# Layer 2's latent attention, scheduled one tile deeper

**Profile.** One profiled execution on the slowest core, in us unless ns is written; L12 is line 12 of the kernel. 1 busy time (PEld: TensorE's weight loads), 2 busy tenths in 40 slices (PEclk: granted clock), 3 DMA queues, 4 the chain that ended last, 5 costly groups with the idle time before them and its releaser, 6 DMA issues. The chain is left out here.

```text
span 2290.0 us, 37243 instructions
## 1 busy us (share of the span) xinstructions
PE 1943.0 (85%) x14872; PEld 1102.4 (48%) x14872; DVE 1680.9 (73%) x3005; ACT 559.3 (24%) x1326; POOL 598.7 (26%) x728
## 2 busy tenths in 40 slices
PE   4488778887788877888775789999999999999876
PEld 3344456444564445644453345555555555555432
DVE  4379754897548975489752688888888888888875
ACT  3122223312232122322221312222222222222221
POOL 0210203102031020310210354444444434443210
PEclk7699977998779987799865899999999999999987
DMA  6447301472014720147103211112121211111100
GB/s 217 147 119 206 101 1 37 126 216 84 1 38 126 213 86 2 38 126 210 35 1 110 84 61 47 47 47 65 29 67 42 62 49 47 47 29 29 33 28 33
DMA packets 134586, 176.57 MB, mean 77 GB/s; under 512 B 46304, under 2 KB 73568, under 8 KB 134288
## 3 DMA queue, kind: packets, MB, share of 16 engines
q1 hardware_dynamic: 134416, 174.20, 25.6%
HBM read 132.09 MB, written 42.07 MB: 76 GB/s over the span
## 5 line engine op out<-in xcount | busy, mean ns | idle before, releaser
L1104 POOL TENSOR_TENSOR early_vare<-early_mv,w_eps 128x1 f32<-128x1 f32 x96 | 30.1, 313 | 834.8 <-DVE early_mv L1168 821.3
L349 PE MATMUL la_ps<-w_xTh,la_wqh 128*128 128x512 bf16 x512 | 196.9, 385 | 17.9 <-DVE la_rot L2104 10.4
L2040 POOL TENSOR_TENSOR la_q<-la_straight,la_rot 128x512 f32<-128x512 f32 x128 | 163.1, 1274 | 162.2 <-DVE la_rot L2104 162.2
L349 PE MATMUL la_ps<-la_woh,la_oTh 128*128 128x512 bf16 x512 | 199.7, 390 | 0.0
L350 PE MATMUL la_ps<-la_wol,la_oTh 128*128 128x512 bf16 x512 | 199.7, 390 | 0.0
L351 PE MATMUL la_ps<-la_woh,la_oTl 128*128 128x512 bf16 x512 | 198.6, 388 | 0.0
L350 PE MATMUL la_ps<-w_xTl,la_wqh 128*128 128x512 bf16 x512 | 195.3, 382 | 0.0
L351 PE MATMUL la_ps<-w_xTh,la_wql 128*128 128x512 bf16 x512 | 195.3, 381 | 0.0
L718 PE MATMUL early_ps<-early_products,w_heads 128*32 128x512 f32 x1024 | 140.7, 676 | 63.7 <-DVE early_products L1319 35.5
L2053 POOL TENSOR_TENSOR la_p<-la_s,la_rec 128x256 f32<-128x256 f32 x128 | 90.0, 704 | 318.8 <-DVE la_rec L2125 318.8
L1986 ACT ACTIVATE la_oTh<-la_ps 128x256 bf16<-128x256 f32 x256 | 84.2, 381 | 304.3 <-PE la_ps L1897 304.3
(11 more groups left out here) (329 smaller groups left out, 4731.1 us busy)
## 6 DMA issues: line engine op xcount, KB each, us to landing
early_vR<-scr_v SPq DMA_DIRECT2D x128, 257.0 KB, 5.1
early_wkv<-wkv SPq DMA_DIRECT2D x32, 512.0 KB, 4.6
la_v<-v SPq DMA_DIRECT2D x64, 256.0 KB, 4.0
k<-early_ctxt SPq DMA_DIRECT2D x32, 256.0 KB, 3.8
v<-early_ctxt SPq DMA_DIRECT2D x64, 128.0 KB, 3.1
scr_p<-early_weights SPq DMA_DIRECT2D x16, 512.0 KB, 2.8
early_pR<-scr_p SPq DMA_DIRECT2D x32, 256.0 KB, 3.7
w_raw_q<-in_Wq SPq DMA_DIRECT2D x8, 1024.0 KB, 7.5
```

The costliest lines, as they stand in the source:

```text
L349: pe.matmul(out, lh[c], rh[c], start=(first and c == 0), stop=False)
L2040: rope_sum.send(pool.tensor_tensor(dst, straight[:, slot, :], rot[:, slot, :], ALU.add))
```

**Starting point.**

- median of three runs: 2288.56 us
- profiled execution, its own time: 2291.78 us
- its span: 2290.0 us
- PE busy: 1943.0 us (85%)
- VectorE (DVE) busy: 1680.9 us (73%)
- ScalarE (ACT) busy: 559.3 us (24%)
- GpSimd (POOL) busy: 598.7 us (26%)
- mean granted TensorE clock: 0.892 of full speed

**Task.**

```python
def _L2_xattn_ref(Q, K, Wq_d, W_qk, Wkv_d, Wv_u):
    E, H = 512, 16
    HD, LQ, LKV = E // H, E // 8, E // 16
    C_q = Q @ Wq_d                                   # 64 columns
    C_kv = K @ Wkv_d                                 # 32 columns
    CqWqk = (C_q @ W_qk).reshape(b, n, H, LKV)
    scores = jnp.einsum('bnhl,bkl->bhnk', CqWqk, C_kv) / jnp.sqrt(LKV)
    attn = jax.nn.softmax(scores, axis=-1)
    V_up = (C_kv @ Wv_u).reshape(b, nkv, H, HD)
    return jnp.einsum('bhnk,bkhd->bnhd', attn, V_up).reshape(b, n, H * HD)
...
    x = x + jnp.tanh(g_xattn[2]) * _L2_xattn_ref(_layernorm(x), ctx_4096, L2_xattn_Wq_d, L2_xattn_W_qk, ...)
    x = x + jnp.tanh(g_ffn[2]) * _L2_ffn_ref(_layernorm(x), L2_ffn_weight, L2_ffn_bias, L2_ffn_gate_w, ...)
```

**Patch.** PE's order becomes: `low(0)`, `up(0)`, `low(1)`, `scores(0)`, and then for each j `up(j+1)`, `low(j+2)`, `turn_weights(j)`, the first half of `scores(j+1)`, `attend(j)`, the second half of `scores(j+1)`. ScalarE and VectorE get matching orders. `low(j)` waits for its own tile's transposed input, where `low(0)` waited for those of all four. The bank plan gives bank 2 in place of bank 4 to the second half of `attend`'s output, and banks 0, 1, 5, 7 to the four transposed inputs. No instruction is added or taken away. In the diff, `up_copies`, `exponentials2` and `weights_copies` are the old ScalarE functions cut in parts, and `spread_keys`, `shift2`, `sums2`, `outputs2` and `add2` those of VectorE.

```diff
--- before.py
+++ after.py
@@ -384,14 +384,16 @@
         for j in range(QUAD):
             plan.append((("hturn", f, j), 2 + j % 2))
     for j in range(QUAD):
-        plan.append((("turn", 4, j), j))
-    for j in range(QUAD + 1):
-        if j < QUAD:
-            plan += [(("low2", j), 2), (("qup2", j), 3), (("vup2", j), 4)]
-            plan += [(("score2", j, 0), 6), (("score2", j, 1), 7)]
-        if j >= 1:
-            plan += [(("prob2", j - 1, 0), 0), (("prob2", j - 1, 1), 1)]
-            plan += [(("out2", j - 1, 0), 5), (("out2", j - 1, 1), 4)]
+        plan.append((("turn", 4, j), (0, 1, 5, 7)[j]))
+    plan += [(("low2", 0), 2), (("qup2", 0), 3), (("vup2", 0), 4), (("low2", 1), 2)]
+    plan += [(("score2", 0, 0), 6), (("score2", 0, 1), 7)]
+    for j in range(QUAD):
+        if j + 1 < QUAD:
+            plan += [(("qup2", j + 1), 3), (("vup2", j + 1), 4)]
+            plan += [(("score2", j + 1, 0), 6), (("score2", j + 1, 1), 7)]
+        if j + 2 < QUAD:
+            plan.append((("low2", j + 2), 2))
+        plan += [(("prob2", j, 0), 0), (("prob2", j, 1), 1), (("out2", j, 0), 5), (("out2", j, 1), 2)]
     for j in range(QUAD):
         plan.append((("turn", 5, j), j))
     for j in range(QUAD):
@@ -789,9 +791,7 @@
                     turn_tile(turn, 4, j)
 
                 def low(j):
-                    if j == 0:
-                        for jj in range(QUAD):
-                            banks.wait_drained(pe, turn, "turn", 4, jj)
+                    banks.wait_drained(pe, turn, "turn", 4, j)
                     banks.wait_free(pe, turn, "low2", j)
                     out = banks.bank("low2", j)
                     three(pe, out[0:64, 0:P], [w["Wqdh"][:, c, :] for c in range(C)],
@@ -817,18 +817,17 @@
                                              start=True, stop=True)
                     banks.fill(last, "vup2", j)
 
-                def scores(j):
+                def scores(j, half):
                     s = j % 2
                     banks.wait_drained(pe, turn, "qup2", j)
-                    for half in range(2):
-                        banks.wait_free(pe, turn, "score2", j, half)
-                        for mm in range(2):
-                            for b in range(2):
-                                last = pe.matmul(
-                                    banks.bank("score2", j, half)[SEQ * b:SEQ * b + SEQ, mm * 256:(mm + 1) * 256],
-                                    qT2[:, s, 2 * half + mm, SEQ * b:SEQ * b + SEQ],
-                                    ckv[:, s, b, :, :].rearrange("p i k -> p (i k)"), start=True, stop=True)
-                        banks.fill(last, "score2", j, half)
+                    banks.wait_free(pe, turn, "score2", j, half)
+                    for mm in range(2):
+                        for b in range(2):
+                            last = pe.matmul(
+                                banks.bank("score2", j, half)[SEQ * b:SEQ * b + SEQ, mm * 256:(mm + 1) * 256],
+                                qT2[:, s, 2 * half + mm, SEQ * b:SEQ * b + SEQ],
+                                ckv[:, s, b, :, :].rearrange("p i k -> p (i k)"), start=True, stop=True)
+                    banks.fill(last, "score2", j, half)
 
                 def turn_weights(j):
                     s = j % 2
@@ -860,17 +859,22 @@
                                 banks.fill(last, "out2", j, half)
 
 
-                for j in range(QUAD + 1):
-                    if j < QUAD:
-                        low(j)
-                    if j >= 1:
-                        turn_weights(j - 1)
-                    if j < QUAD:
-                        up(j)
-                    if j >= 1:
-                        attend(j - 1)
-                    if j < QUAD:
-                        scores(j)
+                low(0)
+                up(0)
+                low(1)
+                scores(0, 0)
+                scores(0, 1)
+                for j in range(QUAD):
+                    if j + 1 < QUAD:
+                        up(j + 1)
+                    if j + 2 < QUAD:
+                        low(j + 2)
+                    turn_weights(j)
+                    if j + 1 < QUAD:
+                        scores(j + 1, 0)
+                    attend(j)
+                    if j + 1 < QUAD:
+                        scores(j + 1, 1)
 
             def ffn2(turn, more):
                 for j in range(QUAD):
@@ -990,7 +994,7 @@
                 banks.wait_filled(act, turn, "low2", j)
                 cq_ready.send(act.activation(cqT[:, s, :], banks.bank("low2", j)[0:64, 0:P], ACT.Copy))
 
-            def attention2_before(turn, j):
+            def up_copies(turn, j):
                 s = j % 2
                 banks.wait_filled(act, turn, "qup2", j)
                 banks.drain(act.activation(qT2[:, s, :, :].rearrange("p m n -> p (m n)"), banks.bank("qup2", j),
@@ -998,12 +1002,15 @@
                 banks.wait_filled(act, turn, "vup2", j)
                 banks.drain(act.activation(v2[:, s, :, :].rearrange("p b n -> p (b n)"), banks.bank("vup2", j),
                                            ACT.Copy), "vup2", j)
+
+            def exponentials2(turn, j):
+                s = j % 2
                 banks.wait_drained(act, turn, "score2", j, 0)
                 banks.wait_drained(act, turn, "score2", j, 1)
                 flat = s2[:, s, :, :].rearrange("p h k -> p (h k)")
                 exp2_ready.send(act.activation(flat, flat, ACT.Exp, scale=float(L2K) ** -0.5))
 
-            def attention2_after(turn, j):
+            def weights_copies(turn, j):
                 for half in range(2):
                     banks.wait_filled(act, turn, "prob2", j, half)
                     banks.drain(act.activation(p2T[:, j % 2, 4 * half:4 * half + 4, :].rearrange("p h n -> p (h n)"),
@@ -1062,13 +1069,18 @@
                 route_exp(turn, 1, e1, R1)
                 hsT_copy(turn, 1)
                 high(turn, 4, 3)
-                for j in range(QUAD + 1):
-                    if j < QUAD:
-                        low2_copy(turn, j)
-                    if j >= 1:
-                        attention2_after(turn, j - 1)
-                    if j < QUAD:
-                        attention2_before(turn, j)
+                low2_copy(turn, 0)
+                up_copies(turn, 0)
+                low2_copy(turn, 1)
+                exponentials2(turn, 0)
+                for j in range(QUAD):
+                    if j + 1 < QUAD:
+                        up_copies(turn, j + 1)
+                    if j + 2 < QUAD:
+                        low2_copy(turn, j + 2)
+                    weights_copies(turn, j)
+                    if j + 1 < QUAD:
+                        exponentials2(turn, j + 1)
                 for j in range(QUAD):
                     banks.wait_filled(act, turn, "turn", 5, j)
                     banks.drain(act.activation(xTf[:, j, :, :].rearrange("p c n -> p (c n)"),
@@ -1390,22 +1402,24 @@
                         ckv[:, s, :, :, :], low_keys.unsqueeze(2).to_broadcast([P, 2, 4, SEQ]),
                         w["quarter"][:, :].unsqueeze(1).unsqueeze(3).to_broadcast([P, 2, 4, SEQ]), ALU.mult), "low2", j)
 
-                def attention2_before(j):
+                def shift2(j, half):
                     s = j % 2
-                    for half in range(2):
-                        heads = slice(8 * half, 8 * half + 8)
-                        banks.wait_filled(dve, turn, "score2", j, half)
-                        scores = banks.bank("score2", j, half).rearrange("p (h k) -> p h k", k=SEQ)
-                        st.link(dve.tensor_reduce(mx2[:, s, heads], scores, AX.X, ALU.max))
-                        banks.drain(dve.tensor_tensor(s2[:, s, heads, :], scores,
-                                                      mx2[:, s, heads].unsqueeze(2).to_broadcast([P, 8, SEQ]),
-                                                      ALU.subtract), "score2", j, half)
-
-                def attention2_after(j):
+                    heads = slice(8 * half, 8 * half + 8)
+                    banks.wait_filled(dve, turn, "score2", j, half)
+                    scores = banks.bank("score2", j, half).rearrange("p (h k) -> p h k", k=SEQ)
+                    st.link(dve.tensor_reduce(mx2[:, s, heads], scores, AX.X, ALU.max))
+                    banks.drain(dve.tensor_tensor(s2[:, s, heads, :], scores,
+                                                  mx2[:, s, heads].unsqueeze(2).to_broadcast([P, 8, SEQ]),
+                                                  ALU.subtract), "score2", j, half)
+
+                def sums2(j):
                     s = j % 2
                     exp2_ready.wait(dve, turn, j)
                     st.link(dve.tensor_reduce(sum2[:, s, :], s2[:, s, :, :], AX.X, ALU.add))
                     st.link(dve.reciprocal(rec2[:, s, :], sum2[:, s, :]))
+
+                def outputs2(j):
+                    s = j % 2
                     for half in range(2):
```

(31 more changed lines are left out.)

**Forecast.** The prediction took PE to set the pace in the attention, with waits in its stream. Taking 42 us off for waits and 4 for the clock gave 2242 us, 2224 to 2259 in 8 cases of 10.

**After the run.** The kernel now needs 2.5% less time.

The changed kernel takes 2234.3 us, the median of four runs (2221.05 to 2237.95), against 2288.98 us in the runs of before. The ratio is 0.9752, with a 95% interval of 0.9728 to 0.9776, so about 57 us are gone by the ratio and 54.7 by the medians. The profiled execution has a span of 2233.9 us, 56.1 us less than before.

A forecast was written before the change was run, and what follows sets the result against it.

The forecast's parts named there:

- waits: PE's waits in layer 2's attention and before `low(0)`: about 46 us in four turns, cut to 42 as some stay.
- the clock: PE's granted clock in the attention: a stream with fewer gaps may keep more of it, 4 us.
- The wait before `attend`: PE's wait for the copy of the values, 0.80 us in a steady tile, three times a turn: to go.
- The wait before `turn_weights` in the last tile of a turn: PE's 3.74 us wait with nothing to put in between: to shrink by about 1 us, the first half being shifted sooner.
- `low(0)`, no longer waiting for all four inputs: Start of a turn's first projection on PE: 1 us sooner by estimate.
- the wait before `turn_weights` in the other three tiles: PE's wait for the exponential, 2.39 us a tile: to go, hidden behind `up(j+1)` and `low(j+2)`.
- The tile of 13.46 us: Tile from 605.31 to 618.77 us, said to hold PE waits of 2.39 us before `turn_weights` and 0.80 before `attend`.
- The prediction's own bound: PE's idle time before the transposes, about 35 us, with 12 waits of 0.80 us before `attend`: 45 us.
- The opposite case: VectorE's `spread_keys(j+2)` waits for ScalarE's late copy; PE waits 3.2 us or more per tile, 2290 us; slower: 0.02.

**Why the range held, and which terms were mis-sized.**

**The main cause.** PE's order in layer 2's attention now has work for the next tiles where it used to wait for the softmax and for the copied values. This pays twice: PE's idle time in the attention falls by 24.3 us (47.0 to 22.7 over four turns), and the same matmuls are done in 22.5 us less (174.4 to 151.9), at a higher granted clock. That the deeper order is the main cause, and not the earlier start of the first projection, is shown by putting that start back: the time is then 2243.78 us, 0.9783 of the kernel before (0.9757 to 0.9809), where the whole change reaches 0.9752.

**The sum came near because two errors offset each other.** The prediction took 42 us off for waits and 4 for the clock, 46 in all, and 54.7 us are gone by the medians. In the profiled execution the waits gave 31.2 us, 11 less than forecast, and PE's busy time in the attention fell by 22.5, 18 more. That the range held is in part luck.

**The waits: right in kind, too large.** The sum had four terms, 46 us before it was cut to 42. The wait before `attend`, 0.80 us in twelve tiles, was to go: 9.6 us forecast, 9.5 measured (13.0 to 3.5). The wait before `turn_weights` in the last tile of a turn was to shrink by 1 us: 4 forecast, 4.3 measured over four turns. `low(0)`, no longer waiting for all four inputs, was to start 1 us sooner: 4 forecast, 6.8 measured (13.0 to 6.2 of waiting); done alone in the old order it brought 12 us (ratio 0.9946), and the surplus came with 10.1 us less busy time in the attention. The term that failed is the wait before `turn_weights` in the other three tiles, priced at 2.39 us each and said to vanish in all three: 28.7 us forecast, 10.6 measured (17.6 to 7.0).

There are two reasons. In the third tile no `low` is left to stand in the gap, and `up` alone (2.2 us) is shorter than the softmax's chain, so 1.75 us stay. And 2.39 us was read in turn 1, where the waits were the longest (1.23, 2.44 and 2.39 us); over the four turns the twelve were 1.47 us on average. The tile of 13.46 us that the prediction described with it was misread too: it said that PE waits 2.39 and 0.80 us in it, but from 605.31 to 618.77 us PE waits 0.80 and 3.74 us, and the 2.39 us lie ahead. The prediction's own bound gave the warning. Its 45 us, all the waits before `turn_weights` and `attend`, held the last tile's, of which it left 2.7 us a turn, so only 34 us of these waits could go.

**The clock: named, and far too small.** The prediction gave it 4 us. PE's busy time in the stage fell by 22.5. Filling PE's gaps in the old order with matmuls that nothing uses, with the same steps still waiting for the same results of other engines, brought the time to 2275.25 us (0.9925 of before, 0.9908 to 0.9942): in turn 1 `attend` fell from 1.93 to 1.14 us, and a tile, from one `turn_weights` to the next, from 13.56 to 11.60 us. So filled gaps raise the clock, and this term made good what the waits fell short. What the 22.5 us are worth in time wasn't measured by itself: in the filled kernel 31.5 us less of busy time took 12.9 us off the attention, as PE then waited for the softmax instead. And 6.5 of the 22.5 us are turn 2 of the profiled execution (33.07 us busy, where the other turns have 39.6), the only turn in which the clock rose within the first 3 us of the attention; whether that belongs to the change or to this execution is open, and the four runs spread from 2221.05 to 2237.95 us.

The other direction was tried in the new order, with the exponential delayed by 2.6 us in each tile: 2283.7 us, 0.9962 of before (0.9943 to 0.998). PE idled 39.4 us more than with the change, and behind the first `turn_weights` of each turn the same matmuls were busy 101.0 us in place of 92.0. Yet its whole attention idled 62.1 us, more than the 47.0 of the kernel before, and was busy 153.8 us and not 174.4. So the total of idle time doesn't decide the clock.

The trace of before would have shown it: the tile's 13.56 us hold 3.2 us of waiting, and a granted clock of 0.70 to 0.74 in those stretches means that over half the time PE was at 1.2 GHz. The Trainium skill, "TensorE: Matmul & The Clock Gate", section "HAM oscillation — how this bites in real kernels", describes a kernel whose PE waits between tiles, so that each tile begins at the lower clock, and advises to restructure so that PE stays warm. The traces agree in the main: 0.74 with the gaps, 1.00 with them filled. They differ in where the clock falls: in turn 1 of the kernel before the transposes right behind a wait of 2.44 us still took 1.09 us, the upper level, and `attend`, 5 us later, took 1.93, the lower one.

**Nothing took over.** The opposite case was that VectorE, held back in its strict order by `spread_keys`, would put a new wait on PE. It did not appear: half of the next scores (1.08 us) stands ahead of `attend`. With both halves behind `attend` it did, though smaller than feared: 8.2 us of waiting for `spread_keys` in all, 15.4 us before `attend`, and 2249.97 us.

**What to carry to other kernels.**

Before a PE gap is priced at its length, read the durations of the matmuls behind it against the same matmuls elsewhere in the trace: if they run at half rate, a filled gap can be worth more than the gap (here the attention lost 46.8 us for 24.3 us of idle time, 6.5 us of it perhaps by chance). Price the gap from all its instances and not from one: here the tile that was read had 2.39 us, and the mean was 1.47. Filling the gaps with unused matmuls is a cheap test for the share of the clock. When busy times of two kernels are compared, split the stage ahead of the change from the part behind it: a chance shift ahead can hide what the gaps cost. And in a software pipeline count the tiles at its end, which have nothing left to fill their waits: of four tiles here, two kept theirs.

**What the runs showed of the hardware.**

- The same 64 matmuls of `attend` take 1.93 us at a granted clock of 0.50 and 1.14 us at 1.00.
- The length of the last gap doesn't decide by itself whether the clock falls. In the changed kernel it fell just behind a gap of 1.75 us in turn 1 (the transposes behind it took 1.52 us, the scores after them 1.98 for 1.08), but in turn 2 of the same execution the transposes took 1.09 us behind a gap of 1.81 us and again behind one of 2.67 us, behind which they took 1.97 in the other three turns. With the exponential delayed, PE waited 2.11 and 2.44 us before `turn_weights` in turn 1 and the transposes still took 1.09 us; they took 1.97 behind 4.46 us. What draws the line wasn't settled.
- The moment at which the clock rises at the start of the attention is worth 4.4 us: in the changed kernel PE was busy 16.1 us up to the first `turn_weights` in three turns and 11.7 us in turn 2.
- Longer gaps cost clock behind them, though far from in proportion. From the first `turn_weights` of each turn on, the same matmuls were busy 92.0 us in the changed kernel, 96.1 with 11.9 us more of waiting before `attend`, and 101.0 with the exponential delayed (one profiled execution each).
